# Padding rows of the expert regions: 384 per expert, written by SyncE before the last two batches' rows

### Which function is being tuned?

```python
x = x + attention(layernorm(x), ctx)      # fp8-rounded projections, 16 heads, self and cross
h = layernorm(x)                          # 2048 tokens
probs = softmax(h @ gate_w.T)             # 8 experts
weights, selected = top_k(probs, 2); weights = weights / weights.sum(-1)
for e in range(8):
    y = silu(h @ w1[e].T) * (h @ w3[e].T) @ w2[e].T
    out = out + cw[:, e:e + 1] * y        # cw: the token's weight for e, 0 where e is not chosen
x = x + out
```

### What was edited?

The padding is written earlier and three times as large. When batch 13 of 0 to 15 (`PAD_B`) has its places, VectorE copies the counts to integers; SyncE, ahead of its load of expert 4's up weights, writes 384 padding rows (`PAD_N * P`) from that place on for each of the eight experts, the same 128 rows three times. GpSimd waits for all eight writes before it scatters the rows of batch 14; the rows of batches 14 and 15 go over the padding. The writes of ScalarE and those at the end on SyncE, and the waits for them, are gone.

```diff
--- before.py
+++ after.py
@@ -27,7 +27,8 @@
 L_NORM, L_QKT, L_SCORE, L_PT, L_HEAD, L_QUANT, L_OUT = 1, 2, 4, 5, 6, 7, 8
 LEAD = 3
 W_OUT = 6
-PADS_SP = 4
+PAD_B = B - 3
+PAD_N = B - PAD_B
 PEELED = 3
 FC = F_ // P
 T_ALL = B * S
@@ -205,7 +206,7 @@
                  "attn h_ok r_in h_st h_mv h_var h_fac x2_ok x2_copied x2T_ps x2T_ok lg_ps lg_ok top_ok topi_ok topf_ok dl_ok ed_ok "
              "den_ok p0_ok p1_ok chosen_ok member_ok rank_ps rank_ok place_ok count_ok placed_ok posf_ok pos_ok "
              "cnt_ok halved tiles_ok scanned skip_ok past_ok jump_ok expf_ok rowf_ok rowg_ok exp_ok row_ok "
-             "tail_ok tail0 tail1 sent0 sent1 padi_ok pads_sent pads_sent1 spare_in"
+             "tail_ok tail0 tail1 sent0 sent1 padi_ok pads_sent spare_in"
              ).split()
     s = namedtuple("Semaphores", names)(*[sem(name) for name in names])
     w_in = [sem(f"w_in{u}") for u in range(NU)]
@@ -273,13 +274,14 @@
             sp.dma_start(ctx_raw[:, :, :], ctxT[b]).then_inc(s.ctx_in, 16)
         for e in range(2, 5):
             sp.wait_ge(m.xw_lo, e - 1)
+            if e == 4:
+
+                sp.wait_ge(s.padi_ok, 1)
+                for i in range(E_):
+                    start = sp.value_load(padi[0:1, i:i + 1], min_val=0, max_val=E_ * REG - PAD_N * P)
+                    sp.dma_start(m.rows[bass.ds(start, PAD_N * P), :].rearrange("(j p) r -> p j r", p=P),
+                                 pads[i].unsqueeze(1).to_broadcast([P, PAD_N, RW])).then_inc(s.pads_sent, 16)
             expert_up(sp, m, wup, e)
-
-        sp.wait_ge(s.padi_ok, 1)
-        for e in range(PADS_SP):
-            start = sp.value_load(padi[0:1, e:e + 1], min_val=0, max_val=E_ * REG - P)
-            sp.dma_start(m.rows[bass.ds(start, P), :], pads[e]).then_inc(s.pads_sent, 16)
-        sp.wait_ge(s.pads_sent, 16 * PADS_SP)
         sp.wait_ge(s.spare_in, 16)
 
     def tensor(pe):
@@ -479,12 +481,6 @@
                 need_b(act, s.tail_ok, b, -1)
                 nc.scalar.activation(row[:, 0, H:RW], tail[:, 0, :], ACT.Copy).then_inc(s.tail0, 1)
                 nc.scalar.activation(row[:, 1, H:RW], tail[:, 1, :], ACT.Copy).then_inc(s.tail1, 1)
-            if isinstance(b, int) and (b, u) == (B + 1, R_PLACE + 1):
-
-                act.wait_ge(s.padi_ok, 1)
-                for e in range(PADS_SP, E_):
-                    start = act.value_load(padi[0:1, e:e + 1], min_val=0, max_val=E_ * REG - P)
-                    act.dma_start(m.rows[bass.ds(start, P), :], pads[e]).then_inc(s.pads_sent1, 16)
 
         def slot(b, u):
             if isinstance(b, int) and b == 0 and u + 1 < NU:
@@ -771,9 +767,9 @@
                 nc.vector.tensor_tensor(catq[:, ko % 2, :], ya[:, :], ym[:, :], ALU.subtract).then_inc(s.catq_ok, 1)
             if u == R_PLACE and has(b - 2):
                 placing(b)
-            if isinstance(b, int) and (b, u) == (B + 1, R_PLACE):
-
-                dve.wait_ge(s.count_ok, B)
+            if isinstance(b, int) and (b - 2, u) == (PAD_B, R_PLACE):
+
+                dve.wait_ge(s.count_ok, PAD_B + 1)
                 nc.vector.tensor_copy(padi[:, :], cntb[:, :]).then_inc(s.padi_ok, 1)
             if isinstance(b, int) and 0 <= NU * b + u - W_OUT - 1 < NU:
                 output_low_parts(NU * b + u - W_OUT - 1)
@@ -903,6 +899,8 @@
                 nc.gpsimd.tensor_tensor(hr[:, 1:2], hr[:, 0:1], neghalf[:, 0:1], ALU.pow).then_inc(s.h_fac, 1)
 
             if u == R_SEND and has(b - 2):
+                if isinstance(b, int) and b - 2 == PAD_B + 1:
+                    pool.wait_ge(s.pads_sent, 16 * E_)
                 need_b(pool, s.tail0, b, -1)
                 need_b(pool, s.pos_ok, b, -1)
                 send(0, s.sent0)
@@ -1024,7 +1022,6 @@
         sp.wait_ge(a.s.row_ok, 1)
         sp.wait_ge(a.s.sent0, 16 * B)
         sp.wait_ge(a.s.sent1, 16 * B)
-        sp.wait_ge(a.s.pads_sent1, 16 * (E_ - PADS_SP))
         rounds(sp, slot, NT)
 
         all_sent(sp)
```

### What does the profiler show before the change?

The page is one execution under the profiler, slowest core; times in us unless marked ns, Lnnn a source line. Parts: engine busy times, 40 slices in busy tenths (PEclk is TensorE's granted clock), DMA queues, the critical chain, the costliest instruction groups (busy, mean ns, idle before and its releaser), DMA issues.

```text
span 1072.9 us, 23366 instructions
## 1 busy us (share of the span) xinstructions
PE 947.4 (88%) x6578; PEld 720.5 (67%) x6579; DVE 887.4 (83%) x2318; ACT 838.9 (78%) x2284; POOL 537.2 (50%) x467
## 2 busy tenths in 40 slices
PE   1569999999999999999999999999997179999990
PEld 0247787877778787877777787777866136666660
DVE  6999999999999989999999999999998574343444
ACT  4689998989899998989899898989994364444440
POOL 3655566565656556565656656565653202222220
PEclk9799999999999999999999999999999589999996
DMA  9600110000000000000000000000021262111117
GB/s 353 247 1 2 71 59 11 7 10 5 15 0 15 10 5 10 5 15 0 15 0 15 10 5 10 5 15 0 11 79 50 71 247 82 59 59 59 57 33 250
DMA packets 25448, 52.83 MB, mean 49 GB/s; under 512 B 3280, under 2 KB 18896, under 8 KB 23216
## 3 DMA queue, kind: packets, MB, share of 16 engines
q1 hardware_dynamic: 18608, 39.33, 10.4%
q0 software_dynamic: 3408, 9.34, 2.5%
q10 hardware_dynamic: 3392, 3.68, 1.0%
HBM read 40.90 MB, written 13.42 MB: 51 GB/s over the span
## 4 chain that ended last, share of the span: by engine, by line
PE 51%; issue 19%; POOL 12%; DVE 11%; DMA 3%; ACT 2%; ACTq 1%; SPq 1%; POOLq 0%; DVEq 0%
PE ps_qkv L340 7%; PE ps_s L322 6%; PE ps_o L384 6%; PE ps_y L372 6%; POOL sfac L894 5%; PE ps_qkv L1051 5%; PE ps_o L1080 4%; PE ps_pT L359 3%; POOL rows L868 3%; PE ps_qT L399 3%; PE ps_pT L1051 2%; PE ps_qT L1051 2%; POOL pp L886 2%; DVE yb L713 2%; PE ps_qkv L350 2%
## 5 line engine op out<-in xcount | busy, mean ns | idle before, releaser
L894 POOL TENSOR_TENSOR sfac<-svar,neghalf 128x6 f32<-128x6 f32 x128 | 254.7, 1990 | 180.1 <-DVE svar L725 178.8
L340 PE MATMUL ps_qkv<-w_parts,xq 128*128 128x512 f16 (+1 forms) x1024 | 194.7, 335 | 24.6 <-DVE w_parts L575 16.9
L503 ACT ACTIVATE pp<-ps_s,nmax 128x128 f32<-128x128 f32 x512 | 185.6, 405 | 20.9 <-DVE nmax L708 18.5
L886 POOL TENSOR_TENSOR pp<-pp,rinv 128x512 f32<-128x512 f32 x128 | 134.1, 1048 | 114.8 <-DVE rinv L704 114.4
L340 PEld LDWEIGHTS ps_qkv<-w_parts,xq 128*128 128x128 bf16 x1024 | 101.8, 100 | 82.4 <-issue 30.4
L322 PE MATMUL ps_s<-qkT 128*128 128x128 f32 x1024 | 136.2, 276 | 0.0
L372 PE MATMUL ps_y<-wp_parts,catq 128*128 128x256 f16 x1024 | 133.4, 273 | 2.4 <-DVE catq L771 2.4
L384 PE MATMUL ps_o<-pT,vv 128*128 128x256 f32 x512 | 132.7, 382 | 0.2 <-DVE yb L713 0.2
L531 ACT ACTIVATE qkT<-ps_qT,lnq 128x512 f32<-128x512 f32 x128 | 103.7, 810 | 29.3 <-PE ps_kT L399 29.2
L322 PEld LDWEIGHTS ps_s<-qkT 128*128 128x128 f32 x1024 | 125.3, 193 | 0.1
L730 DVE TENSOR_TENSOR work<-work,sfac 128x768 f32<-128x768 f32 x128 | 122.8, 959 | 0.0
(11 more groups left out here) (172 smaller groups left out, 1878.8 us busy)
## 6 DMA issues: line engine op xcount, KB each, us to landing
w_raw<-in_wup SPq DMA_DIRECT2D x8, 1024.0 KB, 4.8
w_parts<-in_wunit SPq DMA_DIRECT2D x7, 1024.0 KB, 10.3
qkT<-rows SPq DMA_DIRECT2D x39, 129.0 KB, 2.1
wp_raw<-in_wdown SPq DMA_DIRECT2D x8, 512.0 KB, 5.7
wp_parts<-in_wpunit SPq DMA_DIRECT2D x7, 512.0 KB, 16.2
ctx_raw<-in_ctxT SPq DMA_DIRECT2D x16, 128.0 KB, 2.0
h_all<-in_x SPq DMA_DIRECT2D x1, 1920.0 KB, 17.4
w_raw<-in_wunit SPq DMA_DIRECT2D x1, 1024.0 KB, 12.9
```

The lines of the kernel that those rows point to most:

```text
L340: last = nc.tensor.matmul(dst, xq[:, version, c, :], wt[:, u, c, lo:lo + w], start=(c == 0 and half == 0), stop=(c == KC - 1 and half == 1))
L503: last = nc.scalar.activation(pp[:, k % 2, j, :], ps_s[:, j * P:(j + 1) * P], ACT.Exp, bias=nmax[:, k % 2, j:j + 1], scale=1.0, accum_out= ...
L886: nc.gpsimd.tensor_tensor(pp[:, k % 2, :, :], pp[:, k % 2, :, :], rinv[:, k % 2, :].unsqueeze(2).to_broadcast([P, UH, P]), ALU.mult).then_ ...
L894: nc.gpsimd.tensor_tensor(sfac[:, k % 2, :], svar[:, :], neghalf[:, :], ALU.pow).then_inc(s.fac, 1)
```

### How fast was the old version?

| | |
|---|---|
| median of 3 runs (lowest, highest) | 1075.39 us (1074.98, 1075.87) |
| the profiled execution: its own time, its span | 1074.73 us, 1072.9 us |
| busy over the span: PE, DVE, ACT, POOL | 88%, 83%, 78%, 50% |
| granted TensorE clock from 845 to 856 us, and from 890 to 920 us | 0.50, 1.00 |
| last scatter of rows by GpSimd starts at | 846.32 us |
| routing's last instruction on VectorE ends at | 848.52 us |

### What did the forecast say?

The prediction took the stretch between the two stages, where TensorE idles, as the bound. Its sum was 1075.4 - 4.2 + 0.3 = 1071.5 us; it expected 1071.4 us, with 8 chances in 10 for 1070.0 to 1072.8.

### Faster or slower?

About level: a run takes 0.43% less time than it did.

The changed kernel takes 1071.05 us (median of 7 runs, 1069.47 to 1073.40) against 1075.39 us before (7 runs): ratio 0.9957, 95% interval 0.9947 to 0.9967. That is 4.3 us less. A second set of 5 runs on another occasion gave 1071.01 us against 1075.20 us, ratio 0.9964 (0.9951 to 0.9977).

A forecast was written before the change was run, and what follows sets the result against it.

The forecast's parts named there:

- VectorE's conversions end 4.3 us earlier and release the next weight load: Between the stages: VectorE's two conversions end near 852.1 instead of 856.41, 4.3 us earlier, releasing SyncE's next weight load.
- The first gather starts near 850, 4 us earlier: SyncE's first tile gather waits only for the last scatter, issued at 846.32, 3.0 us to land: about 4 us earlier.
- All of it moves along, and the steady tiles give nothing back: Expert stage: the weight-load chain pacing the first eight tiles moves along; steady tiles, bound by TensorE, give nothing back.
- both paths: Between the stages: VectorE's conversions releasing the weight load, 4.3 us earlier, and the first gather, about 4 us earlier.
- The added work costs 0.2 to 0.4 us: Attention stage: one added copy on VectorE, with a wait for the count just computed, costs 0.2 to 0.4 us.
- The eight early writes take 15 to 20 us, so GpSimd doesn't wait: Attention stage, from 803.7: larger writes, fewer instructions, some 15 to 20 us, so no wait at batch 14's scatter, 834.7.
- The bound of 27 us: Early writes: 3072 rows at 1.11 us per 128 on one queue take 27 us and land near 834.
- the other side: Early writes take over 35 us, GpSimd's scatter and last two batches' routing slip 5 us or more; kernel near 1076.5.
- Sum: Whole kernel: 1075.4 less 4.2 gained plus 0.3 added is 1071.5 us.

### Why was the prediction right?

The change takes the padding writes out of the stretch between the attention stage and the expert stage, where TensorE is idle, and makes them some 40 us earlier: the first write is issued at 805.0 instead of 845.4. **Main cause.** The writes held two engines there: ScalarE issued four of them (4.45 us) ahead of its table load and its first weight conversions, and SyncE waited for all to land before the first gather. With both holds gone the kernel takes 1071.0 instead of 1075.4 us. With both put back, as writes that nothing reads, and the early writes kept, it took 1075.9 us, so they are worth 4.9 us.

The times below are from a profile of the changed kernel whose early part ran nearly as before: it stands 0.1 us behind the kernel before at 80 us and 0.2 us at 773 us, ahead of everything that the change adds.

- *VectorE's conversions end 4.3 us earlier and release the next weight load.* Right in kind, 0.5 us short in size: counted from ScalarE's last routing instruction, that load starts at 7.5 us instead of 12.3, which is 4.8 us earlier. VectorE no longer waits for ScalarE, as forecast; its two conversions overlap by 0.1 us and end at 851.83, where 852.1 was forecast. The changed kernel:

```profile
844.36 0.19 ACT L483 ACTIVATE row<-tail 128x2 f32<-128x2 f32 x1
...
844.56 1.28 ACT L1126 ACT_TABLE_LOAD   x1
...
848.42 1.22 DVE L1146 SCALAR_TENSOR_TENSOR wp_parts<-wp_raw,wp_parts 128x1024 f16<-128x1024 f32 x1
...
849.55 2.28 DVE L1141 SCALAR_TENSOR_TENSOR w_parts<-w_raw,w_parts 128x2048 f16<-128x2048 f32 x1
...
850.41 0.34 SPq L1012 DMA_DIRECT2D qkT<-rows  x1
...
851.87 0.33 SPq L63 DMA_DIRECT2D w_raw<-in_wup  x1
```

and the kernel before:

```profile
844.13 0.19 ACT L481 ACTIVATE row<-tail 128x2 f32<-128x2 f32 x1
...
856.44 0.33 SPq L62 DMA_DIRECT2D w_raw<-in_wup  x1
```

- *The first gather starts near 850, 4 us earlier.* Right: 850.41 against 854.05.
- *All of it moves along, and the steady tiles give nothing back.* Right. The sixth tile's transposes start at 883.08 instead of 886.90 (changed kernel first, then the kernel before), and the span is 1068.5 instead of 1072.9 us.

```profile
883.08 0.38 PE L1056 MATMUL ps_kT<-ident,qkT 128*128 128x128 f32 x2
...
886.90 0.38 PE L1059 MATMUL ps_kT<-ident,qkT 128*128 128x128 f32 x2
```

  The prediction led both paths to the same end without saying that each can take the gain back alone. With ScalarE's four writes alone put back the kernel took 1075.06 us, all of the gain lost, though the gather stayed 2.9 us early. With SyncE's four and its wait alone put back it took 1074.5 to 1074.7 us, some 3.5 us lost, though the gather was held for only 2.2 of the 3.9 us: the first tile then arrives 2.2 us later, ScalarE converts expert 4 only behind it, and the weight load after that waits. I had expected 1072.5 to 1074 us there, so this second path was mis-sized; part of the difference is a fall of TensorE's clock seen in one of two traces.
- *The added work costs 0.2 to 0.4 us.* Not settled: with all late writes put back the kernel took 0.5 us more than before by the medians, but the ratio of 1.0011 (1.0001 to 1.0021) is 1.2 us and leaves 0.1 to 2.3 us open. The traces show where it could lie. Between 773 us and the scatter of batch 14, three of six profiles with eight early writes lost 1.0 to 1.1 us against the one profile of the kernel before, and the other three at most 0.3 us. In the ten microseconds from 805 us of the trace before, each other trace shifted by its distance at 773 us, the granted clock was 0.66 in the first three, and 0.83 in the other three, in the kernel before and in the one with twice as many early writes, which lost 0.1 us up to 825 us. So the 1.0 us goes with a longer stay at TensorE's lower level. The writes' traffic alone doesn't bring that on, as it was as heavy in the profiles without it (the DMA engines' mean busy share there was 0.88 to 0.96, and 0.90 to 0.94 in the three); whether the change makes it likelier, no run shows.
- *The eight early writes take 15 to 20 us, so GpSimd doesn't wait.* Right, at the edge: they start at 805.0, take 19 to 20 us and land near 825, 10 us ahead of the scatter of batch 14 at 834.85. The bound of 27 us, from the old pace of 1.11 us per 128 rows, was too high: an issue of 384 rows takes SyncE 1.4 us. With twice as many early writes the scatter started 8.4 us later, behind the last of them, and the kernel took 1080.45 us, so the danger named as the other side was real, with a margin of 10 us against it.
- *Sum.* 4.2 us gained less 0.3 us added was forecast, which gives 1071.5 us; the forecast itself said 1071.4. Measured are 4.9 less 0.5 by the medians; the two errors cancel in part, and that 1071.05 us lies so close is partly luck.

On the table load, the Trainium skill, "ScalarE: Activation LUTs", section "What ACT_TABLE_LOAD costs", gives 1283 ns for the load and a drain of about 1380 ns beside it. This trace agrees with the first (1.28 us) and shows no second: the next ScalarE instruction starts 0.01 to 0.02 us behind the load, before and after the change. By the page's sum ScalarE's conversions would come some 1.4 us later in both kernels; in the changed one 0.75 us of that would pass unseen, as ScalarE's second conversion ends at 848.80 and VectorE takes it up at 849.55, so the gain on this path would be larger by that much (an estimate from the page's figure).

### What carries over to other kernels?

In a stretch between two stages, list every engine that does its last thing there, and see what each holds up behind it; here one set of small writes held two engines, and putting back either hold alone lost all or most of the gain. Work whose place is not known until the end can often be done early and too large, if what comes later overwrites the surplus: it costs traffic in a stretch that has little, and one wait, which must be shown to end early, because behind it the cost is one for one. And compare two traces from a common point behind what varies by chance.

### What did the runs show of the hardware?

- The granted clock differs between executions of one program. At 70 to 75 and 75 to 80 us it was 0.50 and 0.82 in one profile of the changed kernel and 0.69 and 1.00 in another (1.00 and 1.00 in the kernel before), and the first was 1.8 us behind the other from then on.
- In ten microseconds with the same work, around 810 us, the granted clock was 0.66 in three profiles and 0.83 in five, and the three lost 1.0 us there against the others; two profiles of one kernel, the changed one, fell on either side.
- In one kernel, six matmuls took 2.51 us in one profile, behind a wait of 2.42 us, and 1.47 us in another, behind a wait of 1.58 us; but at another tile of that other profile the same six took 1.47 us behind a wait of 2.30 us. The seven runs of the changed kernel spread over 4 us, as much as the effect studied; the two longest (1073.4 and 1072.8 us) have a mean granted clock of 0.964, the others 0.968 or 0.969.
- Eight writes of 384 rows of 1,032 bytes, with a place read at run time, cost SyncE 1.4 us each to issue, and 1.9 us each behind eight others still under way; a write of 128 rows cost 1.1 us. The large ones are bound by their traffic: 16 took 38.6 us, 2.4 us each, 6.3 MB from HBM to HBM at 164 GB/s.
- A load of 1 MB issued behind the eight writes landed 11.8 us after its issue in one profile and 12.6 us in another, against 5.3 us in the kernel before.
